# Reordering the handover into the routed experts, the share, the place reads and the goal copies

### What is the reference?

```python
xn = _layernorm(x, axis=-1)
# s: linear attention over 16 heads
q = _l2norm(proj(Wq)); k = _l2norm(proj(Wk)); v = proj(Wv) / C ** sigmoid(norm_const)
kv = jnp.einsum('nhcd,nhce->nhde', k, v)
attn = jnp.einsum('nhcd,nhde->nhce', q, kv)
s = attn.transpose(0, 2, 1, 3).reshape(N, C, d) @ Wo.T
# g: top-2 of 8 experts, 4096 tokens of 128 values, inner width 256
probs = jax.nn.softmax(x @ wg.T, axis=-1)
topk_w, topk_idx = jax.lax.top_k(probs, 2)
topk_w = topk_w / jnp.sum(topk_w, axis=-1, keepdims=True)
expert_w = jnp.sum(jax.nn.one_hot(topk_idx, E) * topk_w[..., None], axis=1)
h1 = jnp.einsum('th,eih->tei', x, w1)
h3 = jnp.einsum('th,eih->tei', x, w3)
y = jnp.einsum('tei,ehi->teh', jax.nn.silu(h1) * h3, w2)
x = x + s * silu(jnp.einsum('te,teh->th', expert_w, y))
```

### What was edited?

- `place_tiles(0)` moves behind the third part's normalisation; `spell_words(0)` moves out of the last turn, behind it; `mask_kv(FIRST)` goes between `spell_words(0)` and `spell_bodies(0)`.
- On TensorE and ScalarE the rest of the last batch's attention is ordered anew: turning the queries follows the masked product at once, attending comes one tile earlier, and the one-element Tanh that loads the table comes after the copy of the queries.
- SyncE reads the first six places ahead of all six copies; in the later trios it reads each place directly ahead of its copy, behind the waits.
- ScalarE makes a trio's shares after the tile and weight copies of the step, no longer ahead of its Tanh.
- `goal_now` is set by GpSimd (`set_goal`), ahead of the last send of the trio before, no longer by VectorE.

```diff
@@ -1445,14 +1445,12 @@
             norm_sums(u, 2)
             if tokens:
                 stat(u + 1)
-            if not tokens:
-                place_tiles(0)
             norm_qk(u, 2)
             if tokens:
                 norm_terms(u + 1)
+            else:
+                place_tiles(0)
             norm_sums(u, 3)
-            if not tokens:
-                spell_words(0)
             if u >= EARLIER:
                 hold(u - EARLIER)
             place_pairs(u)
@@ -1463,8 +1461,9 @@
                 turn_heads(u + 2)
 
         run(dve, turn)
+        spell_words(0)
+        mask_kv(FIRST)
         spell_bodies(0)
-        mask_kv(FIRST)
         return list_rest
 
     def gpsimd(pool):
@@ -1588,15 +1587,14 @@
 
         def last(what):
 
-            if what == "multiplied":
+            if what == "turned":
                 keep_kvo(FIRST)
-            if what == "turned":
                 keep_q(FIRST)
+                nc.scalar.activation(warm, m.eps_ln, ACT.Tanh)
             if what == "kept":
                 keep_s(FIRST)
 
         run(act, turn)
-        nc.scalar.activation(warm, m.eps_ln, ACT.Tanh)
         return last
 
     def tensor(pe):
@@ -1838,13 +1835,11 @@
         def load_next(b, of=(0, 1)):
 
             for i in of:
-                places = [sp.value_load(m.tile_place[0:1, ds(BODY * (b + 1) + s, 1)], min_val=0, max_val=PLACES - 1)
-                          for s in range(TRIO * i, TRIO * i + TRIO)]
                 sp.wait_ge(x_turned[TRIO * i + TRIO - 1], b + 1)
                 sp.wait_ge(goal_kept[i], b + 1)
                 sp.wait_ge(share_made[i], b + 1)
-                for j in range(TRIO):
-                    copy_tile(sp, m, TRIO * i + j, places[j]).then_inc(x_loaded[i], 16)
+                for s in range(TRIO * i, TRIO * i + TRIO):
+                    load_tile(sp, m, s, BODY * (b + 1) + s).then_inc(x_loaded[i], 16)
 
         def load_y(k):
             once(sp, summed[k % LINE], k // LINE)
@@ -1858,11 +1853,12 @@
         def rows_of(u):
             sp.wait_ge(L.scattered[u], 16 * 2 * TB)
 
+        sp.wait_ge(L.lists_made, 1)
+        places = [sp.value_load(m.tile_place[0:1, s:s + 1], min_val=0, max_val=PLACES - 1) for s in range(BODY)]
         for u in range(EARLIER):
             rows_of(u)
-        sp.wait_ge(L.lists_made, 1)
         for s in range(BODY):
-            load_tile(sp, m, s, s).then_inc(x_loaded[s // TRIO], 16)
+            copy_tile(sp, m, s, places[s]).then_inc(x_loaded[s // TRIO], 16)
         load_next(0)
         with sp.Fori(1, HELD - 1) as b:
             load_next(b)
@@ -1898,33 +1894,46 @@
         nc.gpsimd.iota(spare, pattern=[[P, BODY]], base=0, channel_multiplier=1).then_inc(spare_made, 1)
 
     def gpsimd(pool):
-        def send(b, i):
+        def set_goal(b, i):
+
+            pool.wait_ge(goal_kept[i], b + 1)
+            once(pool, y_sent[i], 16 * TRIO * b)
+            pool.sem_inc(send_go, 1)
+            nc.gpsimd.tensor_copy(goal_now[i], goal[:, ds(BODY * b + TRIO * i, TRIO)]).then_inc(goal_set[i], 1)
+
+        def send(b, i, following):
 
             pool.wait_ge(goal_set[i], b + 1)
             for j in range(TRIO):
+                if j == TRIO - 1 and following:
+                    set_goal(*following)
                 pool.wait_ge(y_kept, nth(b, TRIO * i + j))
                 pool.sem_inc(send_go, 1)
                 pool.indirect_dma_start(m.outputs, bass.IndirectOffsetOnAxis(goal_now[i][:, j:j + 1], 0),
                                         y_out[i][:, j * P:(j + 1) * P], None).then_inc(y_sent[i], 16)
 
+        def sends(b, i):
+            send(b, i, (b, 1) if i == 0 else (b + 1, 0))
+
         def add_x(k):
             pool.wait_ge(scaled[k % LINE], k // LINE + 1)
             nc.gpsimd.tensor_tensor(res[k], res[k], tokens(m.x, k), ALU.add).then_inc(res_made[k], 1)
 
         scatter_rows(pool, m, [(FIRST * TB + j, c) for j in range(SOON) for c in range(2)], L.scattered[FIRST])
         later = [(t, c) for t in range(FIRST * TB + SOON, TILES) for c in range(2)]
+        set_goal(0, 0)
         for b in range(EARLY):
             for i in range(2):
                 n = 2 * b + i
                 scatter_rows(pool, m, later[n * len(later) // (2 * EARLY):(n + 1) * len(later) // (2 * EARLY)], L.scattered[FIRST])
-                send(b, i)
+                sends(b, i)
         with pool.Fori(EARLY, BODIES - 1) as b:
             for i in range(2):
-                send(b, i)
+                sends(b, i)
         add_x(0)
-        send(BODIES - 1, 0)
+        sends(BODIES - 1, 0)
         add_x(1)
-        send(BODIES - 1, 1)
+        send(BODIES - 1, 1, None)
         add_x(2)
 
     def vector(dve, list_rest):
@@ -1952,11 +1961,7 @@
         def keep_y(b, s):
             dve.wait_ge(y_made, nth(b, s))
             if s % TRIO == 0:
-                i = s // TRIO
-                once(dve, y_sent[i], 16 * TRIO * b)
-                dve.wait_ge(goal_kept[i], b + 1)
-                nc.vector.tensor_tensor(goal_now[i], goal[:, ds(BODY * b + TRIO * i, TRIO)], spare[:, TRIO * i:TRIO * (i + 1)],
-                                        ALU.max).then_inc(goal_set[i], 1)
+                once(dve, y_sent[s // TRIO], 16 * TRIO * b)
             dve.wait_ge(weight_made[s // TRIO], b + 1)
             nc.vector.tensor_scalar(y_out[s // TRIO][:, s % TRIO * P:(s % TRIO + 1) * P], ps_y[s % 2][:, 0:P],
                                     weight[s // TRIO][:, s % TRIO:s % TRIO + 1], None, ALU.mult).then_inc(y_kept, 1)
@@ -2030,8 +2035,6 @@
         def pairs(b, first=False, end=False, part=None):
             expert = experts(act, b)
             for s in range(SB):
-                if s % TRIO == 0:
-                    share_out(b, s // TRIO)
                 act.wait_ge(h_made, nth(b, s))
                 nc.scalar.activation(th[s % 3], ps_h[s % 3][:, 0:EI], ACT.Tanh, scale=0.5).then_inc(th_made, 1)
                 if s + 2 < SB:
@@ -2044,9 +2047,9 @@
                     if s + 3 == SB:
                         ahead = experts(act, b + 1)
                     keep_w(b + 1, s + 3 - SB, ahead(s + 5 - SB))
+                if s % TRIO == 0:
+                    share_out(b, s // TRIO)
                 if first and s == 0:
-                    last("turned")
-                if first and s == 1:
                     last("kept")
                 if (k := hand_at(part, s, 5)) is not None:
                     gate(k)
@@ -2061,7 +2064,7 @@
         act.wait_ge(L.words_made, WORD_STEPS)
         first = experts(act, 0)
         keep_w(0, 0, first(2))
-        last("multiplied")
+        last("turned")
         for s in range(1, 3):
             keep_w(0, s, first(s + 2))
         run(act, pairs, rest, listed=HELD - 2, known=lambda: act.wait_ge(L.words_made, 2 * WORD_STEPS))
```

### What did one profiled run look like?

How to read it: one execution, slowest core, us unless ns; L and a number is a source line. 1 busy time by engine, 2 the same in 40 slices (tenths; PEclk the granted TensorE clock), 3 DMA queues, 4 the chain that set the end, 5 groups by cost and what they waited for, 6 DMA issues and landing times. The chain is left out here.

```text
span 695.6 us, 15954 instructions
## 1 busy us (share of the span) xinstructions
PE 592.6 (85%) x4825; PEld 354.7 (51%) x4826; DVE 566.7 (81%) x1505; ACT 497.0 (71%) x843; POOL 327.1 (47%) x466
## 2 busy tenths in 40 slices
PE   3587765999999999999999999977999699999940
PEld 2465554233333333333333333475888589989940
DVE  3999998588979888897978887789888698778887
ACT  1357796698999999899999989823455567767821
POOL 0134346244544433454443344351777747776661
PEclk9799998799999999999999999999999899999985
DMA  8000001000644456664455660050222323333655
GB/s 215 16 16 31 19 14 60 1 1 2 114 92 86 73 95 114 114 112 92 88 74 93 114 115 3 1 211 2 73 86 86 87 57 100 99 89 91 177 153 158
DMA packets 76266, 56.06 MB, mean 81 GB/s; under 512 B 6528, under 2 KB 70848, under 8 KB 75968
## 3 DMA queue, kind: packets, MB, share of 16 engines
q1 hardware_dynamic: 70688, 46.01, 30.7%
q0 software_dynamic: 4352, 8.99, 3.8%
q10 hardware_dynamic: 1184, 0.56, 0.3%
HBM read 15.36 MB, written 28.65 MB: 63 GB/s over the span
## 5 line engine op out<-in xcount | busy, mean ns | idle before, releaser
L787 ACT ACTIVATE attend_prob<-attend_ring 128x1024 f32<-128x1024 f32 (+1 forms) x320 | 280.1, 953 | 17.0 <-PE attend_ring L933 15.0
L731 POOL TENSOR_SCALAR_AFFINE_SELECT attend_prob<-attend_prob 128x256 f32<-128x256 f32 x256 | 118.1, 485 | 142.4 <-ACT attend_prob L787 141.6
L953 PE MATMUL attend_ps_o<-attend_prob,attend_v_slot 128*32 128x512 f32 (+3 forms) x1536 | 157.4, 498 | 0.0
L1907 POOL DMA_INDIRECT expert_outputs<-routed_linear_gated,routed_expert_goal_now x72 | 70.7, 981 | 36.5 <-issue 19.0
L933 PE MATMUL attend_ring<-attend_qk_slot 32*128 32x512 f16 (+3 forms) x672 | 80.1, 329 | 8.1 <-ACT attend_prob L787 6.3
L1033 POOL DMA_INDIRECT slots<-rows,slot_index x64 | 62.1, 971 | 36.0 <-issue 33.3
L933 PEld LDWEIGHTS attend_ring<-attend_qk_slot 32*128 32x128 f16 x672 | 22.4, 91 | 106.8 <-ACT attend_prob L787 37.6
L953 PEld LDWEIGHTS attend_ps_o<-attend_prob,attend_v_slot 128*32 128x32 f32 x1536 | 33.7, 108 | 45.0 <-issue 37.8
L2083 PE MATMUL routed_linear_ps_c<-outed_linear_head_normed,head_turned 128*128 128x128 f32 x384 | 52.4, 281 | 1.0 <-ACT head_turned L2017 1.0
L369 POOL TENSOR_TENSOR project_parts_q<-project_rotated_q,project_parts_q 128x1024 f16<-128x1024 f32 x8 | 17.6, 2202 | 70.2 <-ACT project_parts_q L417 70.2
L2083 PEld LDWEIGHTS routed_linear_ps_c<-outed_linear_head_normed,head_turned 128*128 128x128 f32 x384 | 48.3, 198 | 1.3 <-issue 1.3
(11 more groups left out here) (293 smaller groups left out, 1307.9 us busy)
## 6 DMA issues: line engine op xcount, KB each, us to landing
slots<-attend_zeros SPq DMA_DIRECT2D x24, 715.0 KB, 10.2
attend_qk_slot<-qk_parts SPq DMA_DIRECT2D x14, 512.0 KB, 3.1
x_pairs<-slots SPq DMA_DIRECT2D x72, 65.0 KB
v_all<-expert_outputs SPq DMA_DIRECT2D x8, 512.0 KB, 5.6
xn_all<-project_xn SPq DMA_DIRECT2D x8, 256.0 KB, 2.3
w<-w_laid SPq DMA_DIRECT2D x1, 2048.0 KB, 7.8
rows<-rows SPq DMA_DIRECT2D x4, 512.0 KB, 3.8
out<-xn_all SPq DMA_DIRECT2D x8, 256.0 KB, 3.1
```

Source lines behind the costliest of these rows:

```text
L731: ins = nc.gpsimd.affine_select(out=edge, in_=edge, compare_op=ALU.is_ge, fill=0.0, base=0, pattern=[[0, 2], [1, P]], channel_multiplier=-1)
L787: nc.scalar.activation(probs(k, pair)[:, :, 0:width], scores[:, :, 0:width], ACT.Exp, scale=HD ** -0.5).then_inc(exp_made[u][pair], 1)
L953: ins = nc.tensor.matmul(ps_o[RB * s:RB * (s + 1), off:QC], v4[slot][:, j, s], probs(k, s // 2)[:, s % 2, at:at + cols], start=j == 0, sto ...
L1907: pool.indirect_dma_start(m.outputs, bass.IndirectOffsetOnAxis(goal_now[i][:, j:j + 1], 0), y_out[i][:, j * P:(j + 1) * P], None).then_inc ...
```

### What were the times without the change?

| | before |
|---|---|
| median of 3 runs | 697.29 us (696.98 to 698.73) |
| profiled execution | 697.29 us, span 695.6 us, mean granted TensorE clock 0.951 |
| busy, TensorE / VectorE / ScalarE / GpSimd | 592.6 / 566.7 / 497.0 / 327.1 us |
| last turn of the linear stage | about 530 to 549 us |
| first tile of the experts turned | 548.87 us |
| steady bodies: up matmuls of successive tiles, 620 to 650 us | 1.45 us apart |
| GpSimd's moves at 600.26, 601.53, 602.79, 604.05 us | 0.96 us each |
| ScalarE's table load at L1599, 545.12 us | 1.28 us |
| SyncE in 540 to 650 us, waiting at L1845 for VectorE's kept goals | 16.7 us in 13 waits |

### What happened to the run time?

The kernel now needs 2.7% more time.

| | before | after |
|---|---|---|
| median | 697.38 us (696.98 to 698.73) | 716.49 us (714.86 to 719.58) |
| ratio | | 1.0274, 95% interval 1.0254 to 1.0294 |
| profiled span | 695.6 us | 715.5 us |
| first tile turned | 548.87 us | 552.75 us |
| first tile of body 3 / body 7 / body 11 turned | 582.44 / 621.28 / 656.14 us | 589.30 / 631.51 / 675.93 us |

The kernel is slower by 19.1 us, the direction forecast, but beyond the range of 700 to 714 us. By the table the gap is 3.9 us at the first tile, 6.9 us at body 3, 10.2 us at body 7 and 19.8 us at body 11, and 19.9 us at the end of the span. So from the start of the last body on nothing is added on balance. Most, 12.9 us, is lost in the eight bodies from 3 to 10, counted from 0.

The account below looks back on a forecast made before the run. From 549 us TensorE (1.45 us a tile) and, to about 610 us, GpSimd's row moves (1.26 us apart) were taken to set the pace; 697.3 + 3.5 + 5.5 + 2.5 - 0.5 = 708.3, taken as 707.5 us for overlap, range 700 to 714.

Parts of the forecast that it names:

- +5.5 us for the steady bodies: Steady bodies: later share and place reads use up 2 us of slack; about 1.25 us per body over some 4.5 bodies.
- +3.5 us for the handover: Handover: later place list, six reads before the first copy, and attention work and table load ahead of the first Tanh; +3.5 us.
- +2.5 us for the goals on GpSimd: GpSimd, full until 610 us: one small added operation per trio, ten trios at 0.2 to 0.3 us; +2.5 us.
- 2.3 us was forecast: Handover: first tile there at about 551.2 us, where TensorE turned it at 548.9 us before.
- 1.7 forecast: Handover: place list about 1.7 us later than 542.7 us, after one more normalisation on VectorE.
- 3.3 us was reckoned: Handover: SyncE reads six places at 0.55 us each before the first copy; 3.3 us in the first tile's sum.
- The table load: Handover: the 1.28 us Tanh load, formerly in ScalarE's idle time, stands ahead of the first Tanh; part of +3.5 us.
- VectorE's gain in the tail: VectorE saves 0.16 us per trio, counting only in the tail; about -0.5 us.
- The way to the other side: Share and reads fit the slack, and VectorE's shorter chain decides: about 695.5 us; chance of faster 0.09.
- the 1.65 us of three reads: Steady bodies: three place reads of 0.55 us move from before the wait to after it, 1.65 us more.

### Why was the prediction right on the side and too low on the size?

The prediction said 707.5 us; 716.49 us was measured, 19.1 us more than before. It forecast a loss in two places, and both were found, but both were sized too small: +5.5 us for the steady bodies against 12.2 us measured, +3.5 us for the handover against 6.2 us. A third term, +2.5 us for the goals on GpSimd, shrank to some 0.5 us. In what follows a tile is 128 rows, a trio is three tiles that share one input buffer, a body is six tiles (two trios; bodies are counted from 0 to 11), the goals are the row numbers by which a tile is written back, the share is a small operation of ScalarE per trio, and the handover is the stretch from the linear stage to the experts' first tiles.

- **Main cause: one trio's loads miss their time in every steady body.** Two moves of the change use up the same slack. ScalarE makes a trio's shares behind the weight copy, and SyncE reads each place directly ahead of its copy, behind the waits for the free buffer. So the share is ready 2.1 us after the trio's last tile was turned, where the last condition before, the kept goals, was met after 0.45 us (620.28 - 619.83), and three place reads stand between the copies. In the trace after, the trio is in place 7.2 us after its last tile was turned (663.92 to 671.13 us) and is needed after 5.8 us, four steps of 1.45 us, and TensorE waits 0.9 to 1.6 us in each of the bodies 3 to 10. With both moves undone the kernel took 704.27 us against 716.49 us, so they carry 12.2 of the 19.1 us. With the share alone undone, and with the reads alone undone, it took 706.74 us each, so each gives 9.75 us back and the two do not add up. Either move by itself nearly fits into the slack of about 2 us that the kernel before had; only the two together overrun it in every body.
- **Step that failed first: the steady bodies, "+5.5 us".** The prediction had the later share and the reads overrun the slack, each body 1.25 us longer, over some 4.5 bodies. The mechanism held, and the latency too: about 7.3 us from turn to landing was forecast, 7.2 us measured. The two factors of the term were mis-sized. The bodies 8 to 10 grew by 1.8 to 2.0 us (8.73, 8.72 and 8.69 became 10.53, 10.69 and 10.56), not by 1.25: after the wait the step that follows is also long, 1.86 us (671.17 to 673.03) in place of 1.45; the profile names nothing that TensorE waits for in it. And the loss was counted for 4.5 bodies, as the rest was thought to be held by GpSimd at its 1.26 us per move; but bodies 2 and 3 already ran at 8.87 and 8.77 us before, TensorE's pace, and became 9.95 and 10.75 us. Only bodies 4 to 6, which took 30.1 us together before, grew by little, to 31.5 us.
- **Left out: the clock.** In the profiled execution, after a wait of 1.63 us in body 7, TensorE's granted clock fell to 0.59 on average between 638.2 and 641.8 us, that is, for part of that time to the lower level, 1.2 GHz. This body took 12.64 us, some 2 us more than its neighbours with 10.29 and 10.53; that is part of the main cause's cost. One execution shows it; whether every one has it is not shown. With both moves undone there is no such dip in the steady bodies (1.00 from 630 to 645 us).
- **The handover, "+3.5 us".** With the share, the reads and the goals as before, and only the handover changed, the kernel took 703.78 us: +6.2 us. Its first half, the list of tile places made later and six reads of it ahead of the first copies, cost 4.2 us alone (701.84 us); in the kernel after the first tile came 3.9 us later (2.3 us was forecast), as the list itself was done 2.2 us later (1.7 forecast), and the first copy was issued 4.2 us after it, with the six reads in between, for which 3.3 us was reckoned. The second half, the new order of the attention's rest, cost 2.3 us alone (699.93 us). The trace puts this loss on VectorE: the first Tanh, behind the copies and the 1.28 us table load, comes 3.0 us later (556.17 against 553.21 us), and two list operations of 1.2 us among the tiles that then follow closely keep VectorE from making it up. How much is the table load's and how much the list operations', no run separates. Nor does one price the clock here: TensorE was granted 1.2 GHz from 549.5 to 556.3 us before and from 550.1 to 560.3 us after. The halves add up: 4.2 + 2.3 = 6.5 against 6.2 us.
- **The table load** took 1.28 us before and after, as the prediction had it. The Trainium skill, "ScalarE activation tables: per-element evaluation and per-set limits", section "What a function is on this engine", puts two functions of different sets one load of 1283 ns apart; this trace agrees with 1.28 us.
- **The goals on GpSimd, "+2.5 us", were priced too high.** The prediction charged ten copies at 0.2 to 0.3 us each, on an engine that it took to be full until 610 us. Moving them back to VectorE, with the share and the reads undone, changed 704.27 to 703.78 us, within the spread of both. The copy is busy for 0.2 us, and in a steady body GpSimd has room for it: three moves at 1.26 us make 3.8 us, and a trio takes TensorE 4.35 us. Where GpSimd has a backlog the forecast mechanism is seen, but small: bodies 4 to 6 took 30.9 us with the copies on GpSimd and 30.0 us without. What the copies cost while the trios run late was not run. VectorE's gain in the tail, forecast as -0.5 us, cannot be seen: with the share and the reads undone, the last tile turned and the end of the span are 32.3 us apart whether GpSimd sets the goals (669.78 to 702.1) or VectorE (670.41 to 702.7).
- **The way to the other side** that the prediction named, that share and reads fit into the slack, nearly holds for each of them alone (74.9 and 74.4 us for the eight bodies, against 73.7 us before) and fails for their sum.

### What carries over to other kernels?

Before moving work towards a buffer's release, add up everything that now lies between the last use and the next need, and compare the sum with that one slack: here two moves that each nearly fit cost 12.2 us together. Let register reads run in the time in which the issuing engine waits, ahead of its waits, and make first what others wait for, such as the small share ahead of the big copies. When the slack is overrun in a loop, count every turn of it and the longer step after the wait, not only the wait.

### What did the runs show of the hardware beyond what was expected?

- A place read and the issue of the copy that uses it on SyncE take 1.17 us per tile when they alternate (666.88 to 668.05 us); with the reads ahead the copies follow each other in 0.53 us (613.29 to 613.82 us in the kernel before). Three tiles thus differ by 1.9 us, not by the 1.65 us of three reads that were reckoned.
- In a stretch otherwise at full clock, one wait of 1.63 us was followed by a low granted clock, while the other waits for a tile in the steady bodies of that kernel, 0.9 to 1.4 us each, were not. The windows view of the kernel after, with TensorE's, its weight loads', VectorE's, ScalarE's and GpSimd's busy time and instructions, then the granted clock, DMA share and GB/s:

```profile
636.50:638.20 1.70, 0.35 (x2) 0.16 (x2) 1.01 (x3) 0.16 (x1) 1.34 (x3) 1.00 0.30 78
638.20:641.80 3.60, 3.60 (x20) 3.60 (x21) 1.17 (x4) 1.78 (x5) 0.98 (x1) 0.59 0.36 92
641.80:645.00 3.20, 3.20 (x28) 3.20 (x28) 1.50 (x7) 1.60 (x6) 0.95 (x1) 0.92 0.06 21
```

  Why this wait and not the others was not settled.
